# Local attention: first guess of the inverse lengths moved to GpSimd, and a new order of work on TensorE, ScalarE and VectorE

**Profiler page.** One profiled execution on the slowest core, in us unless ns is written; L12 is line 12 of the kernel. 1 busy time (PEld: TensorE's weight loads), 2 busy tenths in 40 slices (PEclk: granted clock), 3 DMA queues, 4 the chain that ended last, 5 costly groups with the idle time before them and its releaser, 6 DMA issues.

```text
span 3331.9 us, 55546 instructions
## 1 busy us (share of the span) xinstructions
PE 2953.2 (89%) x20718; PEld 1618.8 (49%) x20844; DVE 2474.0 (74%) x5263; ACT 1777.8 (53%) x4719; POOL 1247.2 (37%) x1131
## 2 busy tenths in 40 slices
PE   4997899999797799999888499999399999999998
PEld 3994466666543366666533266666123333333332
DVE  8323889898486898989487666663598888888883
ACT  3112566666422466666522466664056766666676
POOL 0001888888200788888300111110213232323221
PEclk8557999999898899999999799999589999999999
DMA  5411111111100011111100211100334343333320
GB/s 142 99 37 70 23 24 30 29 25 34 30 1 20 12 27 31 24 35 24 35 7 1 60 39 39 39 26 12 102 95 122 84 117 89 112 94 108 98 79 15
DMA packets 166443, 173.60 MB, mean 52 GB/s; under 512 B 22619, under 2 KB 153989, under 8 KB 161669
## 3 DMA queue, kind: packets, MB, share of 16 engines
q1 hardware_dynamic: 159774, 166.86, 18.7%
q10 hardware_dynamic: 6400, 3.18, 0.4%
HBM read 85.34 MB, written 55.31 MB: 42 GB/s over the span
## 4 chain that ended last, share of the span: by engine, by line
PE 69%; DVE 19%; ACT 7%; issue 3%; DMA 2%; SPq 1%; POOL 0%; POOLq 0%; ACTq 0%; DVEq 0%
PE ps L1476 7%; PE ps L1451 6%; PE ps L475 6%; PE ps L1466 6%; PE ps L104 5%; PE ps L512 4%; PE ps L263 3%; PE ps L502 3%; PE ps L761 3%; ACT l_pm L556 3%; PE ps L767 2%; PE ps L773 2%; PE ps L487 2%; DVE h_mx L1656 2%; PE ps L534 2%
## 5 line engine op out<-in xcount | busy, mean ns | idle before, releaser
L1656 DVE TENSOR_REDUCE h_mx<-ps 128x1 f32<-128x512 f32 x1024 | 646.6, 682 | 76.1 <-PE ps L1451 75.8
L1581 ACT ACTIVATE h_pt<-ps 128x512 f32<-128x512 f32 x1024 | 549.7, 601 | 225.9 <-PE ps L1466 220.5
L556 ACT ACTIVATE l_pm<-ps,l_nmx 128x128 f32<-128x128 f32 x1024 | 366.9, 384 | 242.2 <-DVE l_nmx L631 242.2
L1451 PE MATMUL ps<-h_ks,h_qs 96*128 96x512 bf16 x1024 | 399.2, 392 | 37.9 <-DMA h_ks<-in_ones 24.1
L1466 PE MATMUL ps<-h_qs,h_ks 96*128 96x512 bf16 x1024 | 388.8, 384 | 6.1 <-ACT h_pt L1581 5.8
L475 PE MATMUL ps<-l_wq,R 128*128 128x512 f32 x512 | 267.6, 648 | 94.9 <-DVE l_t L622 43.2
L461 POOL TENSOR_TENSOR l_t<-l_t 128x1024 f32<-128x1024 f32 x128 | 302.1, 2360 | 53.3 <-DVE l_t L622 53.3
L429 POOL TENSOR_TENSOR l_pm<-l_pm,l_rc 128x1024 f32<-128x1024 f32 x128 | 242.9, 1898 | 199.8 <-DVE l_rc L661 199.8
L1476 PE MATMUL ps<-h_pt,h_va 128*32 128x512 f32 x2048 | 274.2, 608 | 0.0
L454 POOL TENSOR_TENSOR l_t<-l_t,l_inv 128x1024 f32<-128x1024 f32 x128 | 243.8, 1904 | 0.0
L1466 PEld LDWEIGHTS ps<-h_qs,h_ks 96*128 96x128 bf16 x1024 | 98.9, 98 | 284.6 <-ACT h_pt L1581 174.7
(11 more groups left out here) (214 smaller groups left out, 6214.8 us busy)
## 6 DMA issues: line engine op xcount, KB each, us to landing
qk_scratch<-h_part SPq DMA_DIRECT2D x96, 384.0 KB, 3.5
h_qs<-qk_scratch SPq DMA_DIRECT2D x16, 1152.0 KB
h_ks<-qk_scratch SPq DMA_DIRECT2D x16, 1152.0 KB
c_w<-in_taps SPq DMA_DIRECT2D x32, 512.0 KB, 5.4
l_vs<-l_vt SPq DMA_DIRECT2D x32, 512.0 KB, 5.7
l_vs<-l_vt SPq DMA_DIRECT2D x32, 384.0 KB, 3.7
a_xin<-in_x SPq DMA_DIRECT2D x16, 256.0 KB, 6.1
s_scratch<-m_s SPq DMA_DIRECT2D x16, 256.0 KB, 2.0
```

The source lines that it names most:

```text
L556: ins = a.e.activation(self.PM[:, k, w8, :], ps[:, 4 + half, 128 * (w8 % 4):128 * (w8 % 4) + 128], ACT.Exp, bias=self.nmx[:, k, w8:w8 + 1] ...
L1451: pe.e.matmul(ps[:, at % 3, :], QS[0:KR, k, h, 128 * qt:128 * qt + 128], KS[0:KR, k, h, :], start=True, stop=True).then_inc(self.seen, 1)
L1581: a.e.activation(self.PT[:, key % 2, j, n, :], ps[:, 3 + at % 3, :], ACT.Exp, scale=1.0 / math.sqrt(8.0)).then_inc(self.exp, 1)
L1656: v.e.tensor_reduce(mx[:, b % 2, u:u + 1], ps[:, at % 3, :], AX, ALU.max, negate=True).then_inc(self.maxed, 1)
```

**Old kernel.**

| | us |
|---|---|
| median of 3 runs | 3321.2 (3319.03 to 3331.09) |
| profiled execution: own time | 3333.74 |
| profiled execution: span | 3331.9 |
| TensorE busy in the span | 2953.2 (89%) |
| VectorE busy in the span | 2474.0 (74%) |
| ScalarE busy in the span | 1777.8 (53%) |
| GpSimd busy in the span | 1247.2 (37%) |

**Reference program.**

```python
h = shift_token(x)                      # half of the features from the token before
q, k, v = jnp.split(h @ wqkv, 3, axis=-1)
q = l2norm(q) * qs                      # q / max(|q|, 1e-12), head by head
k = l2norm(k) * ksc
q, k = rotary_xpos(q, k)                # q * cos * scale + rotate_half(q) * sin * scale
sim = jnp.einsum('bhwid,bhwjd->bhwij', bq * 8.0, bk)
sim = jnp.where(mask, -jnp.finfo(sim.dtype).max, sim)
attn = jax.nn.softmax(sim, axis=-1)
o = jnp.einsum('bhwij,bhwjd->bhwid', attn, bv)
x = x + o @ wo
```

**Patch.** The first guess goes from VectorE (three instructions in `guess`) to GpSimd (two instructions: the shift is replaced by a product with -0.5 in the conversion). TensorE projects the values at the head of a step instead of after the scores, and makes the output projection ahead of the scores, so that the products with values follow the scores directly. ScalarE copies the values first, and takes both squares ahead of both halves of the exponentials. VectorE makes `swing` of half 0 and adds the residual ahead of the two maxima.

```diff
 gpsimd, once in four steps:
-                g.wait_ge(s["guessed"], NB * self.layer + b + 1)
+                g.wait_ge(s["sums"], o + 4 * b + 4)
+                g.wait_ge(s["unit"], o + 4 * b - 4)
+                g.step(g.e.tensor_scalar(x, x, 1e-24, None, ALU.max))
+                g.settle()
+                g.step(g.e.tensor_scalar(y.bitcast(I32), x.bitcast(I32), -0.5, 1597463007.0, ALU.mult, ALU.add))
 tensor:
         for i in range(-self.AHEAD, n + 3):
+            u = i + 2
+            if 0 <= u < n:
+                b, c = u // 4, u % 4
+                pe.wait_ge(s["pt1"], o + min(i - 2, n))
+                pe.wait_ge(s["vput"], o + u)
+                pe.e.matmul(ps[:, 7, :], R[:, b, c * 128:c * 128 + 128], WQ[:, 1024:1536],
+                            start=True, stop=True).then_inc(s["vmm"], 1)
...
-                        pe.wait_ge(s["vput"], o + min(i + 2, n))
+                        pe.wait_ge(s["vput"], o + min(i + 3, n))
...
+            if i >= 6 and i % 4 == 2:
+                (output projection, unchanged, now ahead of the scores)
             if 0 <= i < n:
                 (scores)
-            if i >= 6 and i % 4 == 2:
-                (output projection)
-            u = i + 2
-            if 0 <= u < n:
-                (projection of the values; waited for pt1 >= o + i - 1)
             u = i - 2
                 (products with values)
 scalar:
         for i in range(-self.AHEAD, n + 3):
+            (copy of the values, u = i + 2)
             (square of half 0; copy of the turned probabilities)
-            if 0 <= i < n:
-                a.wait_ge(s["turned"], 2 * (o + i - 1))
-                exps(i, 0)
             (square of half 1)
-            (copy of the values, u = i + 2)
             if 0 <= i < n:
+                a.wait_ge(s["turned"], 2 * (o + i - 1))
+                exps(i, 0)
                 exps(i, 1)
             (copy of the turned queries)
 vector:
-            highest(i, 0)
             swing(i + self.AHEAD, 0)
-            highest(i, 1)
-            cross(i + self.AHEAD, 0)
             (residual, once in four steps, unchanged)
+            highest(i, 0)
+            highest(i, 1)
+            cross(i + self.AHEAD, 0)
...
                 v.wait_ge(s["sq"], 2 * (o + u + 1))
+                v.wait_ge(s["root"], NB * self.layer + b - 1)
                 (sums of squares)
-            if i % 4 == 0:
-                guess((i + 8) // 4)
```

More of the change, by code:

```diff
@@ L371, in signals @@
                  "expd", "pt1", "oput", "sums", "swung", "crossed", "kput", "top", "rc", "pt0", "radd",
-                 "mixed", "root", "guessed", "unit", "scaled", "zero", "tabs")
+                 "mixed", "root", "unit", "scaled", "zero", "tabs")
         out = {n: k.sem(f"loc_{n}") for n in names}
@@ L390, in __init__ @@
         self.ss, self.inv = sb("l_ss", [128, 2, 64]), sb("l_inv", [128, 2, 64])
-        self.tmp, self.nt = sb("l_tmp", [128, 64]), sb("l_nt", [128, 64])
+        self.nt = sb("l_nt", [128, 64])
         self.QT = sb("l_qt", [128, 2, 4, T])
@@ L489, in tensor @@
                     ins.then_inc(s["turned"], 1)
+            if i >= 6 and i % 4 == 2:
+                b = i // 4 - 1
+                pe.wait_ge(s["oput"], o + 4 * b + 4)
+                pe.wait_ge(s["qput"], o + min(i + 4, n - 1) + 1)
+                for j in range(4):
+                    ins = pe.e.matmul(ps[:, 3, :], WO[:, j, :], self.OT[:, b % 2, j, :], start=(j == 0), stop=(j == 3))
+                ins.then_inc(s["added"], 1)
             if 0 <= i < n:
@@ L560, in scalar @@
         for i in range(-self.AHEAD, n + 3):
+            u = i + 2
+            if 0 <= u < n:
+                b, c, p = u // 4, u % 4, u // 4 % 2
+                a.wait_ge(s["vmm"], o + u + 1)
+                if b >= 2:
+                    a.wait_ge(s["pv"], 2 * (o + 4 * b - 4))
+                    a.wait_ge(s["vs"][p], self.vs_landed(b - 2))
+                a.e.copy(self.VT[:, p, c, :], ps[:, 7, :]).then_inc(s["vput"], 1)
             u = i + self.AHEAD
@@ L633, in highest @@
                                   AX, ALU.max, negate=True).then_inc(s["top"], 1)
[L635 to L647, removed]
         for i in range(-self.AHEAD, n + 3):
```

**After the run.** New time over old: 0.9877, so faster.

The changed kernel takes 3281.02 us (median of 4 runs, 3276.97 to 3292.40), beside 3322.27 us (median of 4) of the kernel before on the same chip: ratio 0.9877, 95% interval 0.9845 to 0.9909. That is 41 us less.

The account below looks back on a forecast made before the run. TensorE, busy 96.02 of 100 us, was taken to bound the kernel; 1.35 us off each of some 27 groups is 36 us, so 3321 becomes 3285 us, 8 times in 10 between 3272 and 3307.

Parts of the forecast that it names:

- The idle time of TensorE: Query projection waiting behind the first guess on VectorE: about 1.35 us lost per group of four steps, 36 us in all.
- the 1.6 us: First guess on VectorE: its maximum takes 1611 ns; on GpSimd the guess costs two instructions of about 245 ns.
- The squares go ahead of the exponentials, which takes those 3 us off the way: ScalarE order: squares ahead of both exponential halves (1.51 us each) take 3 us off the way to the next projection.
- TensorE's own work stays the same: TensorE in the reordered steps: its own work was claimed unchanged, with TensorE nearly always busy.
- The new tie: Second half of turned probabilities waits for ScalarE's values' copy: round estimated at 7.1 us, hardly under the plain step's 7.23.

**Why the prediction was right in direction and size, and what it missed.**

**Main cause.** The gain comes from taking the first guess of the inverse lengths off VectorE. With the guess moved to GpSimd alone, and every order as before, the kernel took 3282.63 us, ratio 0.9872 (0.9850 to 0.9895); the whole change took 3281.02, ratio 0.9877 (0.9845 to 0.9909). With the new orders alone and the guess left on VectorE it took 3331.18, ratio 1.0009 (0.9999 to 1.0019).

**The idle time of TensorE, right.** The prediction gave 1.35 us of each group of four steps, 33.69 us, to the guess: late maxima, late exponentials, a late square, and a projection that waits for it. The chain of waits of the kernel before shows the links between the guess, L641, and the query projection (L631 a maximum of scores, L577 the square):

```profile
1412.49 0.57 DVE l_nmx L631
...
1414.59 0.50 ACT l_sq L577
```

With the guess moved alone the group fell to 32.31 us, by 1.38, and the stretches with query projections by 19.0 us in each layer, 38 in all beside the 36 forecast.

**What the 1.6 us are, missed.** The prediction read 1611 ns as what the guess's maximum takes. Some 0.2 us are work, by the 195 ns of the shift behind it, which has the same size; the rest is a wait for GpSimd's addition of 2.36 us, which runs then. With the maximum left out of the kernel before, the shift took 1.6 us instead of 0.2, and the kernel won 0.18% (0.09 to 0.28) only. In the three traces with the guess on VectorE its first instruction ended 0.04 to 0.06 us after such an addition in all 96 cases, whether it took 1.03 or 2.90 us. On GpSimd the maximum takes 366 ns, in none of 32 cases over 369, and the second instruction 244; the prediction had about 245 for each. The Trainium skill, page "SBUF — State Buffer", section "SBUF: two separate sides", says that VectorE in a two-port mode and GpSimd share a pair of ports under an exclusive lock, held for a whole instruction. The ends in these traces, 0.04 to 0.06 us after the addition, agree with that; no trace shows which mode VectorE was in.

**"The squares go ahead of the exponentials, which takes those 3 us off the way", wrong as a gain.** The chain of the kernel before has one half of the exponentials, 1.51 us, ahead of the square. With the guess gone from VectorE the projection no longer waits for a square, wherever it stands: the kernel with the guess moved alone keeps the second one behind half of the exponentials and has TensorE busy 100.00 us of 100. With the guess still on VectorE the new order does not help either: a group took 33.58 us, 0.11 less than before, because the lateness now reaches the turned probabilities by way of both halves of the exponentials and the copy of the values.

**"TensorE's own work stays the same", wrong.** The changed group is 31.53 us, 0.78 under that with the guess moved alone. Whatever 128x128 matmul followed the scores took 0.2 us more: the values 1.06 instead of 0.86 us, the output projection 3.63 instead of 3.43. The products with values follow them at 1.08 us, as they did behind the values. With the values put back behind the scores the group was 32.31 us and the kernel 3299.10. The Trainium skill, page "TensorEngine Tiling (Array Packing)", section "Key Properties", says that a change of tiling mode drains TensorE. A step of the kernel before changes the shape of the tiles four times, one of the changed kernel three times, and the 0.2 us agree with one drain less; what a drain costs by itself was not measured.

**The new tie, right in the full steps, left out in the last ones.** The prediction put the round over exponentials, copy of the queries and copy of the values at 7.1 us, hardly under the step. It is 6.83 us in the last steps, and in the full steps it hides behind TensorE's 7.03. But the last steps of each layer have no query projection: there TensorE needs less, a step took 5.65 us before, and now takes the 6.83 of the round. From the last query projection to the end of the layer this cost 8.4 us in the first layer (98.1 us against 89.7 with the guess moved alone) and 12.6 in the second. About 4 of the latter, by which the two layers differ, are TensorE's clock at the very end of the layer: granted 0.68 of full speed on average between 1600 and 1616 us of the changed kernel, so partly at the lower of its two levels (1.2 and 2.4 GHz), and 1.00 in that window with the guess moved alone. The last output projection then took 6.41 us instead of 3.71:

```profile
1607.85 6.41 PE ps L506 x8
```

Why the clock fell there is open: TensorE had been busy 14.78 of the 20 us before 1600, and 14.98 of the 20 before 850, at about the same place of the first layer, where the clock stayed at 1.00. It also fell in the kernel before, to 0.68 on average over the last 16 us of either layer, where the last output projections took 6.08 and 6.00 us. With the values' copy put between the two halves of the exponentials the last steps fell to 95.8 us in each layer, at a clock of 1.00, but the full ones grew by about 5, and the time was 3278.83 us.

**The sum.** The prediction had one term, 36 us for the idle time, and it measured 38.0. Three more stand in the two layers of the profiled executions. With the guess moved alone the last steps also fell, by 5.4 and 5.3 us, of which some 4 each are the clock (an estimate: the last output projection fell by 2.3 to 2.4 us, and the turned probabilities and products ahead of it by 0.8 to 0.9 each). The orders gave 18.2 us in the full steps (8.6 and 9.6) and took 21.0 back in the last ones: 2.8 us lost in these two executions, and no difference that the intervals of the two times show. Together that is 38.0 + 10.7 + 18.2 - 21.0 = 45.9 us, and 41 between the medians. So the forecast is near because its one term is the one that counts, and by luck as well: the gains and losses that it left out add up to 7.9 us only.

**What to carry to other kernels.**

A short instruction with a long duration and no idle time before it may be waiting inside: set its end beside the end of what GpSimd runs. Here dropping it handed the wait to the next one of its kind, and moving the sequence to GpSimd ended it. When an order is changed in a software pipeline, work out the longest round over the other engines for the steps at the end too, in which the bounding engine has less to do, and time each part of the change alone before giving it credit.

**What the runs showed of the hardware.**

- A VectorE instruction on 64 elements a partition, SBUF to SBUF, met by a GpSimd addition of 2.36 us ended 0.04 to 0.06 us after that addition in all 96 cases of three traces, and so took 1.03 to 2.90 us; the shift behind it took 195 to 197 ns in the kernel before. It was the first of a sequence, float or integer, that bore the wait.
- A 128x128 float32 matmul sequence right behind 64x64 tiled matmuls took 0.2 us more than behind whole-array ones (values 1.06 and 0.86 us, output projection 3.63 and 3.43); 128x64 tiles took 1.08 us behind the 64x64 ones and behind the whole array.
- At the end of a layer the granted clock averaged 0.68 over 16 us in some stretches and 1.00 in others of the same kernel, and the same output projection took 6.41 and 3.71 us.
